# First layer of an audio tower: conv and down as products of rounded parts, the weights' preparation inside the tile slots, and four steps reordered

**Profiler page.** The page is one execution under the profiler, slowest core; times in us unless marked ns, Lnnn a source line. Parts: engine busy times, 40 slices in busy tenths (PEclk is TensorE's granted clock), DMA queues, the critical chain, the costliest instruction groups (busy, mean ns, idle before and its releaser), DMA issues.

```text
span 4665.6 us, 119233 instructions
## 1 busy us (share of the span) xinstructions
PE 4432.7 (95%) x43016; PEld 3952.5 (85%) x43016; DVE 3333.5 (71%) x6915; ACT 2640.0 (57%) x5596; POOL 1959.1 (42%) x2582
## 2 busy tenths in 40 slices
PE   3999999999999985999999999999999999999997
PEld 2888888888888864899999999999999999998986
DVE  4888888888888863566666666666666666666665
ACT  2666666666666643455555555555555555555553
POOL 1455555555555531334334334334334334334333
PEclk9999999999999997999999999999999999999998
DMA  2000000000000001000000000000000000000000
GB/s 84 20 24 20 24 24 24 22 22 24 24 24 21 23 15 39 8 8 8 15 9 8 15 9 8 15 9 8 15 9 8 15 9 8 15 9 8 15 5 11
DMA packets 64945, 79.30 MB, mean 17 GB/s; under 512 B 8758, under 2 KB 51126, under 8 KB 64438
## 3 DMA queue, kind: packets, MB, share of 16 engines
q1 hardware_dynamic: 64566, 74.07, 5.4%
HBM read 49.40 MB, written 24.64 MB: 16 GB/s over the span
## 4 chain that ended last, share of the span: by engine, by line
PE 56%; DVE 2%; issue 1%; ACT 1%; POOL 1%; DMA 0%; ACTq 0%; DVEq 0%; SPq 0%; POOLq 0%
PE bA L938 11%; PE bA L939 9%; PE bA L940 9%; PE bS L1223 4%; PE bO L1245 3%; PE bA L1307 3%; PE bB L938 2%; PE bB L1208 2%; PE bB L1209 2%; PE bB L940 2%; PE bB L939 2%; PE bA L1308 2%; PE bT L1261 2%; PE bO L1254 1%; PE bO L1249 1%
## 5 line engine op out<-in xcount | busy, mean ns | idle before, releaser
L1638 POOL TENSOR_TENSOR sqs_lo<-sq,sqs_hi 128x768 fp32r<-128x768 f32 x256 | 477.9, 1867 | 676.7 <-ACT sqs_hi L1358 673.1
L1449 DVE TENSOR_TENSOR qk_lo<-bA,qk_hi 128x384 fp32r<-128x384 f32 x512 | 284.5, 556 | 538.6 <-ACT qk_hi L1358 538.5
L1377 ACT ACTIVATE phi<-bB 128x768 f32<-128x768 f32 x256 | 207.4, 810 | 665.1 <-PE bB L1209 665.1
L1596 POOL TENSOR_TENSOR yT_lo<-tanh_y,yT_hi 128x384 fp32r<-128x384 f32 x256 | 259.4, 1014 | 556.8 <-ACT yT_hi L1358 556.8
L1358 ACT ACTIVATE qk_hi<-bA 128x384 fp32r<-128x384 f32 x512 | 251.6, 491 | 203.7 <-PE bA L940 203.5
L1459 DVE TENSOR_TENSOR aT<-bS,mask 128x1024 f32<-128x1024 f32 x256 | 311.0, 1215 | 2.0 <-PE bS L1228 1.3
L1367 ACT ACTIVATE sq<-bA 128x384 f32<-128x384 f32 x512 | 250.3, 489 | 62.0 <-DVE qk_lo L1449 61.8
L518 PE MATMUL bank<-down_sb,hqT 128*128 128x256 f32 x1128 | 278.7, 389 | 1.0 <-ACT hqT L600 1.0
L616 ACT ACTIVATE kblk<-gu,kb_masked,rowmask 128x128 f32<-128x128 f32 x752 | 271.3, 463 | 8.1 <-PE gu L542 8.1
L518 PEld LDWEIGHTS bank<-down_sb,hqT 128*128 128x128 f32 x1128 | 204.3, 190 | 52.8 <-issue 32.6
L938 PE MATMUL bA<-fc_lo,yT_hi 128*128 128x256 f32 x768 | 230.6, 300 | 12.9 <-ACT pre L1407 6.2
(11 more groups left out here) (245 smaller groups left out, 15104.2 us busy)
## 6 DMA issues: line engine op xcount, KB each, us to landing
xT<-in_x SPq DMA_DIRECT2D x94, 256.0 KB, 2.6
h_scratch<-h SPq DMA_DIRECT2D x188, 64.0 KB, 1.9
hx<-h_scratch SPq DMA_DIRECT2D x32, 256.0 KB, 2.7
out<-res SPq DMA_DIRECT2D x32, 256.0 KB, 2.2
hx<-h_scratch SPq DMA_DIRECT2D x64, 64.0 KB, 2.5
out<-res SPq DMA_DIRECT2D x64, 60.0 KB, 1.8
q<-in_fc_q SPq DMA_DIRECT2D x2, 1024.0 KB, 6.4
wq_sb<-in_wq SPq DMA_DIRECT2D x1, 1024.0 KB, 5.0
```

The lines of the kernel that those rows point to most:

```text
L1449: dve.tensor_tensor(dst, src, hi.bitcast(fp32), ALU.subtract).then_inc(S[done], 1)
L1638: pool.tensor_tensor(sqs[1][:], sq[:], sqs[0][:].bitcast(fp32), ALU.subtract).then_inc(S["sq_lo"], 1)
```

**Timings so far.**

| what | value |
|---|---|
| time, median of 3 | 4659.44 us |
| the profiled execution | 4667.47 us, its span 4665.6 us |
| busy over the span: TensorE, VectorE, ScalarE, POOL | 95%, 71%, 57%, 42% |
| first conv matmul starts at | 74.98 us |
| granted TensorE clock, 60 to 120 us / 1000 to 1100 us | 0.83 / 1.00 |
| TensorE busy in 1750 to 1800 us, between the layers | 8.94 of 50 us |

**Task.**

```python
# tokens: conv with stride 2 over pairs of rows, plus the pair's mean, then a layer norm
x = einsum('btki,oik->bto', xb, conv_w) + conv_b + xb.mean(axis=2)
h = (x - mu) * rsqrt(var + 1e-5) * ln_gamma + ln_beta
# attention over the 64 batch entries of one token, 16 heads of 16 columns
h = h + attn(layernorm(h))
# feed-forward; fp4(x) rounds blocks of 16 to the FP4 grid and scales them back
def fp4_linear(x, w): return einsum('bsk,nk->bsn', fp4(x), fp4(w))
g, u = fp4_linear(ln, w_gate), fp4_linear(ln, w_up)       # 256 -> 704
h = h + fp4_linear(silu(g) * u, w_down)                   # 704 -> 256
# fp4: scale = max|block| / 6; the nearest of 0, .5, 1, 1.5, 2, 3, 4, 6 times scale
```

**Modification.** Conv and down become `product3` of parts hi and lo in fp32r. For conv, ScalarE copies `x` to its high part (`x_copy`) and POOL subtracts it (`x_low`, between beta and the second norm's factors). For down, ScalarE's copy of the transposed `hq` becomes the high part and VectorE subtracts it from PSUM (`hq_low`). VectorE's `h2_add` goes between x_q's block maxima and its scales. ScalarE takes `hq`'s magnitude ahead of x_q's and copies `h1` earlier. POOL forms `h0b` behind hq's product. The weights' preparation leaves its own block and lies in slots 0 to 4: POOL does the block products, ScalarE the magnitudes, the rounding takes two VectorE instructions in place of four, and the transposes go three to a bank. `fp4_scales` is now `fp4_amax` and `fp4_inverse`.

```diff
                 def conv(t, par):
-                    pe.wait_ge(S[f"x_loaded{par}"], t * 8 + (16 - 8 * par))
+                    wait(pe, "x_low", t + 1)
                     for c in range(2 * KC):
-                        last = pe.matmul(cv[:, 0:DM], xT[par][:, c, :], conv_sb[:, c, :], start=c == 0,
-                                         stop=c == 2 * KC - 1)
+                        last = product3(pe, cv[:, 0:DM], [x[:, c, :] for x in xTs], [w[:, c, :] for w in conv_w0],
+                                        c == 0, c == 2 * KC - 1)
...
                 def down(t):
-                    wait(pe, "hqT_copied", t - 3, 2)
+                    wait(pe, "hqT_split", t - 3, 2)
                     for f, (o, w) in enumerate(F0C):
-                        last = pe.matmul(cv[:, 0:DM], hqT[0:w, f, :], down_sb[0:w, f, :], start=f == 0,
-                                         stop=f == len(F0C) - 1)
+                        last = product3(pe, cv[:, 0:DM], [x[0:w, f, :] for x in hqT], [x[0:w, f, :] for x in down_w0],
+                                        f == 0, f == len(F0C) - 1)
...
+                def x_copy(t, par):                       # ScalarE
+                    act.wait_ge(S[f"x_loaded{par}"], t * 8 + (16 - 8 * par))
+                    wait(act, "conv_done", t)
+                    copy(xTs[0][:], xT[par][:], "x_high")
...
                 def slot(t, par):                         # ScalarE
                     if exists(t, 3):
                         xq_copy(t)
                     if exists(t, 1):
                         v_copy(t, 1 - par)
+                    if exists(t, 3):
+                        h1_copy(t, 1 - par)
+                    if exists(t, -1):
+                        x_copy(t + 1, 1 - par)
...
-                    if exists(t, 3):
-                        h1_copy(t, 1 - par)
...
+                    if exists(t, 3):
+                        hq_magnitude(t)
                     if exists(t, 2):
                         xq_magnitude(t)
-                    if exists(t, 3):
-                        hq_magnitude(t)
...
+                def hq_low(t):                            # VectorE
+                    wait(dve, "hqT_copied", t - 3, 2)
+                    dve.tensor_tensor(hqT[1][:, 0:5, :],
+                                      pt[:].rearrange("p a b -> p (a b)")[:, 0:640].rearrange("p (f t) -> p f t", t=128),
+                                      hqT[0][:, 0:5, :].bitcast(fp32), ALU.subtract).then_inc(S["hqT_split"], 1)
+                    dve.tensor_tensor(hqT[1][0:64, 5, :], pt[0:64, 1, 128:256], hqT[0][0:64, 5, :].bitcast(fp32),
+                                      ALU.subtract).then_inc(S["hqT_split"], 1)
...
                     if exists(t, 3):                      # VectorE's slot
                         glu_gate(t - 3, 0)
                         glu_up(t - 3, 0)
+                    if exists(t, 4):
+                        hq_low(t)
+                    if exists(t, 0):
+                        n_st = ln0_statistics(t)
                     if exists(t, 2):
                         h_st = h1_add(t - 2, par)
                     if exists(t, 0):
-                        n_st = ln0_statistics(t)
                         row_moments(n_st, 1)
...
                         hq_scales(t - 3)
                     if exists(t, 2):
-                        x_st = xq_scales(t - 2)
-                        xq_scaled(x_st)
+                        x_st = xq_amax(t - 2)
                     if exists(t, 4):
                         h2_add(t - 4, par)
+                    if exists(t, 2):
+                        xq_scales(x_st)
+                        xq_scaled(x_st)
...
+                def x_low(t, par):                        # POOL
+                    wait(pool, "x_high", t + 1)
+                    pool.tensor_tensor(xTs[1][:], xT[par][:], xTs[0][:].bitcast(fp32), ALU.subtract)\
+                        .then_inc(S["x_low"], 1)
...
                 def slot(t, par):                         # POOL
+                    if exists(t, 4):
+                        wait(pool, "hqb_step", t - 3, ROUND2_OPS)
+                        fp4_scaled(pool, hq[:], hq[:], small, 1, 128, F0).then_inc(S["hq_ready"], 1)
                     if exists(t, 1):
                         pool.wait_ge(S["gb_step"], 3 * (t - 1) + 2)
                         wait_step(pool, "h1_step", t - 3, H1S, 1)
                         pool.tensor_tensor(h0b[1 - par][:], h0[:], outb_bc[:], ALU.add).then_inc(S["gb_step"], 1)
-                    if exists(t, 4):
-                        wait(pool, "hqb_step", t - 3, ROUND2_OPS)
-                        fp4_scaled(pool, hq[:], hq[:], small, 1, 128, F0).then_inc(S["hq_ready"], 1)
...
                         pool.tensor_tensor(h0[:], h0[:], tokb_bc[:], ALU.add).then_inc(S["gb_step"], 1)
+                    if exists(t, -1):
+                        x_low(t + 1, 1 - par)
+                    if exists(t, 0):
                         wait(pool, "st1", t + 1, ST1)
                         rsqrt(t, 1)
...
+                    if isinstance(t, int) and t == 0:     # VectorE, in slot 0, 1, 2, ...
+                        weight_scales("up", 2)
+                        weight_round("gate")
+                    if isinstance(t, int) and t == 1:
+                        weight_round("up")
+                        weight_scales("down", 1)
...
+                    if isinstance(t, int) and t == 2:     # TensorE; "up" later in slot 2, down in slot 4
+                        weight_jobs("gate")
```

More of the change, by code:

```diff
@@ L91, in blocks, with fp4_amax, fp4_inverse @@
     return ap.rearrange("p (b k) -> p b k", k=BLOCK)
-SCALE_OPS, ROUND_OPS, ROUND2_OPS = 4, 4, 2
-FP4_OPS = SCALE_OPS + 1 + ROUND_OPS + 1
-def fp4_scales(dve, st, x, small, rows, width, gain=1.0):
+SCALE_OPS, ROUND2_OPS = 4, 2
+def fp4_amax(dve, st, x, small, rows, width):
+    st.add(dve.tensor_reduce(small[:rows, 0, :width // BLOCK], blocks(x), AX.X, ALU.max, apply_absolute_value=True))
+def fp4_inverse(dve, st, small, rows, width, gain=1.0):
     amax, scale, inv = (small[:rows, k, :width // BLOCK] for k in range(3))
-    st.add(dve.tensor_reduce(amax, blocks(x), AX.X, ALU.max, apply_absolute_value=True))
     st.wait()
@@ L107, in fp4_scales @@
     st.add(dve.reciprocal(inv, inv))
+def fp4_scales(dve, st, x, small, rows, width, gain=1.0):
+    fp4_amax(dve, st, x, small, rows, width)
+    fp4_inverse(dve, st, small, rows, width, gain)
 def fp4_scaled(eng, out, x, small, k, rows, width):
@@ L133, in fp4_round2 @@
     st.add(dve.scalar_tensor_tensor(out, m, MAGIC, v, ALU.max, ALU.subtract))
[L136 to L144, removed]
 def audio_tower(nc, x, conv_w, conv_b, tok_g, tok_b, qkv_w, q_b, k_b, v_b, out_w, out_b, gate_w, up_w,
@@ L185, in layer0 @@
         gate_w0, up_w0 = (tuple(sb(f"{n}_{p}", [128, KC, F0], fp32r) for p in ("hi", "lo")) for n in ("gate", "up"))
-        down_sb = sb("down_sb", [128, len(F0C), DM])
+        down_w0 = tuple(sb(f"down_{p}", [128, len(F0C), DM], fp32r) for p in ("hi", "lo"))
         convb_bc, tokg_bc, tokb_bc, outb_bc = (sb(n, [128, DM]) for n in ("convb_bc", "tokg_bc", "tokb_bc", "outb_bc"))
@@ L190, in layer0 @@
         eighths, rowmask, kb_masked = sb("eighths", [128, 8]), sb("rowmask", [128, 4]), sb("kb_masked", [128, KC, 4])
+        conv_w0 = tuple(sb(f"conv_{p}", [128, 2 * KC, DM], fp32r) for p in ("hi", "lo"))
         xT = [sb(f"xT{i}", [128, 2 * KC, 128]) for i in range(2)]
+        xTs = sb("xT_hi", [128, 2 * KC, 128], fp32r), sb("xT_lo", [128, 2 * KC, 128], fp32r)
         y0 = sb("y0", [128, DM])
@@ L214, in layer0 @@
         hq = sb("hq", [128, F0])
-        hqT = sb("hqT", [128, len(F0C), 128])
+        hqT = tuple(sb(f"hqT_{p}", [128, len(F0C), 128], fp32r) for p in ("hi", "lo"))
         h2 = [sb(f"h2_{i}", [128, DM]) for i in range(2)]
-        binade = sb("binade", [128, 2048])
+        binade = sb("binade", [128, F0])
         small = sb("small", [128, 3, 128])
@@ new lines, in layer0 @@
+        wconv, wsmall, wqkv, wout = sem("wconv"), sem("wsmall"), sem("wqkv"), sem("wout")
+        wconst, vones, wfold, vbias = sem("wconst"), sem("vones"), sem("wfold"), sem("vbias")
+        wconv_hi, wconv_lo = sem("wconv_hi"), sem("wconv_lo")
+        wpad, wtrans, whigh, wlow, wdown = sem("wpad"), sem("wtrans"), sem("whigh"), sem("wlow"), sem("wdown")
+        W = {n: {k: sem(f"{n}_{k}") for k in ("loaded", "scales", "scaled", "abs", "round", "ready")}
+             for n in ("gate", "up", "down")}
@@ L388, in wait_stored, with slots @@
                 eng.wait_ge(S[f"{name}{par}"], t * 16 + (32 - 16 * par))
-        def slots(eng, slot):
+        def slots(eng, slot, weights):
             first = 6
@@ L394, in slots @@
             for t in range(first):
+                weights(t)
                 slot(t, t % 2)
@@ L420, in slot, with weights @@
                         store(t - 4, par)
-                load(0, 0)
-                slots(sp, slot)
+                def weights(t):
```

(187 more changed lines are left out.)

202 lines of the change are left out of this document (71 added, 131 removed).

**Forecast.** TensorE sets the first layer's 17.18 us slot; after the change VectorE's work and waits hold it at 16.6 us. 4659 less 50 (slots) less 30 (setup) gives 4579 us, 8 in 10 between 4525 and 4640.

**Outcome.** Run time went down by 1.8%.

The changed kernel took 4576.01 us (median of four runs, 4570.04 to 4583.55), the kernel before 4658.84 us in the same comparison (4654.64 to 4665.62): ratio 0.9822, 95% interval 0.9801 to 0.9842. The profiled execution took 4570.04 us, its span 4568.1 us.

The account below looks back on a forecast made before the run.

Parts of the forecast that it names:

- The sum: Whole kernel: 4659 us less 50 us for the first layer's slots and 30 us for the setup, giving 4579 us.
- the slots: First layer's loop: a slot of 16.6 us, 0.55 us less than 17.18, over 92 tiles 50 us.
- the setup: Before the first conv at 74.98 us: conv begins after few loads, weights' rounding moves into five slots; 30 us gained.
- TensorE's work: First layer: conv's 12 matmuls 1.44 us, down's 18 2.16 us; 1.3 us saved, TensorE could do a slot in 15.9 us.
- VectorE won't follow TensorE: First layer's slot: VectorE has 15.7 us of work plus about 1 us of waits, so the slot is 16.6 us.
- h2_add in the shadow of the small scale: VectorE, first layer: h2_add, about 0.4 us, slips into x_q's small scale, 1.18 us instead of 0.2 beside POOL's product.
- POOL and ScalarE have room for x's two parts: First layer: POOL and ScalarE can take on forming x's two parts; no time was added for it.
- Contention of VectorE and POOL: First layer: x_q's small scale on VectorE lasts 1.18 us instead of 0.2 beside POOL's product.

**Why the prediction was right in its time, and which of its steps missed.**

The main cause of the measured 1.8% is the loop of the first layer: its slot fell from 17.18 to 16.41 us, 64 us over 83 slots. It took two things together. With conv and down put back to fp32 and all else changed, the slot was 17.19 us (4633.3 us); with the rounded products in place and three orders put back, it was 17.08 us (4638.4 us). Either half alone gives the slot 0.1 us or nothing, both give 0.77 us. The smaller cause is the weights' preparation inside the slots: the kernel with both products in fp32, whose slot is that of the kernel before, was still 0.7% or about 33 us faster.

- **The sum.** The forecast was 4579 us, from 50 us for the slots and 30 us for the setup, and 4576.0 us were measured. In the profiled executions both terms were larger: the loop gave 64.0 us and the time until the first store 43.1 us, with the first conv product at 8.84 instead of 74.98 us. Against that stood two losses which the sum did not have, 8.6 us in the slot that loads the second layer's weights and 5.2 us at the loop's end. That makes 93.3 us in the first layer where 80 us were forecast, and with 4.2 us behind it 97.5 us between the profiled spans; the medians lie 82.8 us apart. So the direction and the two sources stand, but that the total came within 3 us is in part luck: terms that were too small and losses that were left out met.
- **TensorE's work, mis-sized.** The forecast was that conv and down save 1.3 us, so that TensorE could do a slot in 15.9 us. They saved 0.30 + 0.54 = 0.84 us, because twelve matmuls take 1.63 us and eighteen 2.34 us, not 1.44 and 2.16, and because the old spans, read from start to the next product's start, were 1.93 and 2.88 us and not 1.99 and 2.94. TensorE's floor is about 16.34 us, not 15.9, by an estimate: with down alone in fp32 TensorE was 99.5% busy and VectorE 84%, and the slot was 16.88 us, from which down's 0.54 us go. The Trainium skill, FP8 and Floating Point Precision, TensorE Precision Notes, has true FP32 as four passes through the array; the trace agrees in ratio: three fp32r matmuls of 0.118 us are 0.35 us for what two records of 0.245 us took, 0.49 us, close to three quarters. Each of the two records is about as long as two such matmuls.
- **That VectorE won't follow TensorE.** Right: with six of down's matmuls left out, 0.68 us of TensorE's work, the slot stayed at 16.42 us, and when one VectorE instruction got 0.41 us longer (POOL's sum put back beside the rounding) it grew by 0.38 us. But the sizes were off, and their errors met: 15.7 us of work and 1 us of waits were forecast, given as a slot of 16.6 us, though they add up to 16.7. Measured are 15.0 us busy (91.3% of 16.41) and 1.4 us idle. `hq_low` cost 0.82 + 0.27 = 1.09 us as forecast. Against it the first rounding step of hq fell from 1.215 to 0.904 us and the small scale of x_q from 1.185 to 0.977 us (means over 600 to 1300 us); the means of VectorE's instructions in a slot add up to 15.7 us before and 16.2 us after, and their busy union stays at 15.0 us, since an instruction that waits for nothing starts up to 0.1 us before the earlier one's end (1004.58 against 1004.67 for the two of `hq_low`).
- **h2_add in the shadow of the small scale, unproved.** It does run there, at 1009.33 us, and the scale ends with POOL's product as before. But behind it VectorE waits 0.48 us for x_q's magnitude, a place that h2_add used to fill. When it was put back together with the two other orders the kernel was as slow as with the magnitudes' order alone (4638.4 against 4635.5 us). No run moved it alone.
- **"POOL and ScalarE have room for x's two parts": the step that missed.** By busy share they had it, 61% and 77%, and between 600 and 1300 us the profile has no wait of TensorE for x's parts. By order they had not: in the slot of the large loads x's copy held ScalarE for 9.9 us, and above all the order of the other work on these two engines carries the gain, for which the sum had no term. With x_q's magnitude taken ahead of hq's again, and nothing else, the kernel took 4635.5 us, a ratio of 0.9940 where the change has 0.9822, about 55 us: hq's magnitude then lies between x_q's and the copies of k and q, `qT` comes 0.69 us later, TensorE waits 0.75 us for it before the scores, VectorE 0.56 us for the scores, and VectorE's result feeds ScalarE again. With POOL's sum h0b ahead of hq's product again the kernel took 4611.5 us, 0.9877, about 26 us: the second step of hq's rounding then lasts 1.30 us instead of 0.89. The two do not add up: with both and the place of h2_add put back it was 0.9944, about 57 us. The prediction priced neither. With the first of them undone the slot is 17.10 us, where it forecast 16.6.
- **Contention of VectorE and POOL.** It is seen in both directions here. The small scale on 16 columns ends when POOL's product ends, after 0.98 us, where the one on 44 columns, alone, takes 0.19 us. POOL's sum, begun during the first rounding step, lasts 1.38 us instead of 0.74, and ends before the second step does. The Trainium skill, SBUF — State Buffer, SBUF: two separate sides, states an exclusive lock of the shared port pair that whoever starts first holds for the whole instruction. The trace agrees in kind: POOL's sum ended 0.59 us after the first rounding step, and the second rounding step 0.74 us after POOL's sum. Both are 0.15 us less than the 0.74 and 0.89 us that each takes alone, which no run here explains. VectorE's read of PSUM beside POOL's product, h2_add, kept its 0.41 us.

The changed kernel is now balanced: TensorE's work of about 16.34 us, VectorE's order of 16.41 us, and ScalarE's chain to `qT`, behind which VectorE waits under 0.2 us for the scores, lie within a tenth or two. That is why a further saving on TensorE alone gave nothing.

**What to carry to other kernels.**

When one engine is relieved, its saving shows only as far as the next chain allows, and that chain is found by order and not by busy share: here an idle share of 23% on ScalarE hid a swap of two instructions that was worth 55 us. Read the waits for the place where an engine sits idle just ahead of a long row of work that another engine waits for, and put independent work there, not behind. Leave out a few instructions of the engine that seems to set the pace, as was done with six matmuls: if the slot stays, it is another one.

**What the runs showed that was not expected.**

- Twelve fp32r matmuls of 256 columns took 1.63 us in the slot, not the 1.42 us that their distance of 0.118 us in a long row gives: the group's first and the change to the next product take about 0.1 us each, and before down's last chunk of 64 rows TensorE stood 0.1 us more (1007.48 to 1007.69).
- Four loads of 1 MB issued ahead of a load of 256 KB delayed it to 13.3 us, where the median is 2.6 us, and cost 8.6 us against the kernel before. The kernel with both products in fp32, without the copy that waits for it, had its load as late (12.8 us) and passed the same stretch in 35.0 instead of 43.1 us. Issuing them elsewhere was not tried.
- The granted clock was 0.67 between 20 and 40 us, when TensorE was busy 8.6 of 20 us, and 0.83 between 120 and 140 us, behind the wait for that load; between 1000 and 1100 us it was 1.00, in the kernels whose TensorE was busy 95% as well.
